# First attention of a two-layer block: a third PSUM bank for q and k, first scores among the last transposes, weight splitting on GpSimd during the steps

### What is the reference?

```python
def _L0_xattn_ref(x, latents, mask, ...):      # x: context (4,77,192); latents: (4,1024,256)
    xn = layernorm(x, ln_x_g, ln_x_b)
    ln = layernorm(latents, ln_l_g, ln_l_b)
    q = ln @ Wq.T
    kv = jnp.concatenate([xn @ Wkv.T, ln @ Wlkv.T], axis=1)   # 77 + 1024 keys
    k, v = (kv[..., :INNER], kv[..., INNER:])                 # 4 heads of 64
    qn = rmsnorm(q, qn_g) * SCALE
    kn = rmsnorm(k, kn_g)
    attn = softmax(where(full_mask, qn @ kn.T, -max))
    return (attn @ v) @ Wo.T + bo

x = x + _L0_xattn_ref(ctx_768, _layernorm(x), ...)   # the change is in here
x = x + _L0_ffn_ref(_layernorm(x), ...)              # mixture of experts, top 2 of 8
x = x + _L1_xattn_ref(_layernorm(x), ctx_768, ...)
x = x + _L1_ffn_ref(_layernorm(x), ...)
```

### What was edited?

There is one PSUM bank for the transposed tile and three for projected q and k. ScalarE copies the transposed queries as well as the keys. The scores of steps 0 and 1 and their exponentials are issued in the last rounds of the tile pipeline. All eight weight pieces of a batch are split during the steps: GpSimd multiplies the piece in place by the scale, ScalarE casts it to the high part, GpSimd subtracts for the low part.

```diff
@@ -356,12 +356,13 @@
         cshift = m.sb("cshift", [M, 1])
         raw = m.sb("w_raw0", [P, 2, PIECE])
         split = m.sb("w_split0", [P, 2, 2, PIECE], F16)
+        ws = m.sb("w_scale", [P, 1])
 
         lo = m.ps("lower_banks", [P, 4, 512])
         mid = m.ps("middle_banks", [P, 2, 512])
         hi = m.ps("upper_banks", [P, 2, 512])
-        zT = [lo[:, i, 0:2 * P].rearrange("p (k t) -> p k t", k=2) for i in range(2)]
-        pqk = [lo[:, 2 + i, :] for i in range(2)]
+        zT = lo[:, 0, 0:2 * P].rearrange("p (k t) -> p k t", k=2)
+        pqk = [lo[:, 1 + i, :] for i in range(3)]
         pv = [mid[:, i, 0:D] for i in range(2)]
         t3 = hi[:].bitcast(F16).rearrange("p a (h t) -> p a h t", t=P)[:, :, 0:4, :].rearrange("p a (f n) t -> p a f n t", f=2)
         sc = lo[:].rearrange("p (s j) q -> p s j q", s=2)
@@ -376,13 +377,13 @@
 
         z_done, t1_done, e1_done, mm_done = m.sem("l_z"), m.sem("l_t1"), m.sem("l_e1"), m.sem("l_mm")
         sq_done, v_ev, ss_done, rn_done, qk_done = m.sem("l_sq"), m.sem("l_v"), m.sem("l_ss"), m.sem("l_rn"), m.sem("l_qk")
-        hi_done, lo_done, t3_done, e3_act, e3_dve = m.sem("l_hi"), m.sem("l_lo"), m.sem("l_t3"), m.sem("l_e3a"), m.sem("l_e3v")
+        hi_done, lo_done, t3_done, e3_done = m.sem("l_hi"), m.sem("l_lo"), m.sem("l_t3"), m.sem("l_e3")
         n_done, bo_done, vc_done = m.sem("l_n"), m.sem("l_bo"), m.sem("l_vc")
         s_done, e_done, pv_done = m.sem("a_s"), m.sem("a_e"), m.sem("a_pv")
         acc_done, den_done, r_done = m.sem("a_acc"), m.sem("a_den"), m.sem("a_r")
         o_done, y_done, x_done, st_done = m.sem("a_o"), m.sem("a_y"), m.sem("a_x"), m.sem("a_st")
         w_ld, w_kept = ([m.sem(f"a_{n}{i}") for i in range(2)] for n in ("w_ld", "w_kept"))
-        w_hi, w_lo = m.sem("a_w_hi"), m.sem("a_w_lo")
+        ws_known, w_scaled, w_hi, w_lo = m.sem("a_ws"), m.sem("a_w_scaled"), m.sem("a_w_hi"), m.sem("a_w_lo")
         recycle(nc, g, m)
         block = st.enter_context(nc.Block())
 
@@ -455,21 +456,22 @@
             def turn_z(first, l):
                 t, i = first + l, l % 2
                 pe.wait_ge(z_done, t + 1)
-                if l >= 2:
-                    pe.wait_ge(e1_done, t - 1)
+                if l >= 1:
+                    pe.wait_ge(e1_done, t)
                 for k in range(2):
-                    last = pe.transpose(zT[i][:, k, :], z[:, i, k * P:(k + 1) * P], g.ident[:])
+                    last = pe.transpose(zT[:, k, :], z[:, i, k * P:(k + 1) * P], g.ident[:])
                 last.then_inc(t1_done, 1)
 
             def project(first, l):
                 t, i = first + l, l % 2
+                if l >= 3:
+                    pe.wait_ge(qk_done, t - 2)
+                    pe.wait_ge(sq_done, t - 2)
                 if l >= 2:
-                    pe.wait_ge(qk_done, t - 1)
                     pe.wait_ge(v_ev, t - 1)
-                    pe.wait_ge(sq_done, t - 1)
                 pe.wait_ge(e1_done, t + 1)
                 for k in range(2):
-                    pe.matmul(pqk[i], lnT[:, i, k, :], w[:, k, 0:2 * D], start=(k == 0), stop=(k == 1))
+                    pe.matmul(pqk[l % 3], lnT[:, i, k, :], w[:, k, 0:2 * D], start=(k == 0), stop=(k == 1))
                 for k in range(2):
                     last = pe.matmul(pv[i], lnT[:, i, k, :], w[:, k, 2 * D:], start=(k == 0), stop=(k == 1))
                 last.then_inc(mm_done, 1)
@@ -479,8 +481,7 @@
                 pe.wait_ge(hi_done, t + 1)
                 pe.wait_ge(lo_done, t + 1)
                 if l >= 1:
-                    pe.wait_ge(e3_act, t)
-                    pe.wait_ge(e3_dve, t)
+                    pe.wait_ge(e3_done, 2 * t)
                 for what in range(2):
                     for part in range(2):
                         for pair in range(2):
@@ -489,11 +490,18 @@
                                                 hl[:, i, part, h:h + 2, :].rearrange("p o d -> p (o d)"), g.ident16[:])
                 last.then_inc(t3_done, 1)
 
-            def scores(b, n, fresh):
+            def scores(b, n):
                 u, k = divmod(n, KT)
                 half, pair = divmod(u, 2)
-                if not fresh:
+                if n >= 2:
                     pe.wait_ge(e_done, STEPS * b + n - 1)
+                else:
+                    pe.wait_ge(e1_done, TB * b + TB)
+                    pe.wait_ge(qk_done, TB * b + TB - 1 + n)
+                if n < TB:
+                    pe.wait_ge(e3_done, 2 * TB * b + 2 * max(n + 1, TB // 2))
+                if n == TB:
+                    pe.wait_ge(vc_done, 3 * b + 3)
                 for product, (kp, qp) in enumerate(((0, 0), (0, 1), (1, 0))):
                     for j in range(2):
                         dims = slice(j * HD0, (j + 1) * HD0)
@@ -539,17 +547,13 @@
             def body(b, more):
                 first = b * TB
                 pipeline([(lambda l: turn_z(first, l), 0, 2), (lambda l: project(first, l), 1, 2),
-                          (lambda l: turn_parts(first, l), 4, 0)])
-
-                pe.wait_ge(e3_act, first + TB)
-                pe.wait_ge(e3_dve, first + TB)
-                pe.wait_ge(vc_done, 3 * b + 3)
-                scores(b, 0, True)
+                          (lambda l: turn_parts(first, l), 4, 0), (lambda l: l >= TB - 2 and scores(b, l - TB + 2), 3, 0)])
                 for n in range(STEPS):
                     if n % 2 == 0:
-                        scores(b, n + 1, n == 0)
+                        if n:
+                            scores(b, n + 1)
                         if n + 2 < STEPS:
-                            scores(b, n + 2, False)
+                            scores(b, n + 2)
                     values(b, n)
                     u, k = divmod(n, KT)
                     if u > 0 and k == 1:
@@ -583,7 +587,7 @@
                 if l >= 2:
                     act.wait_ge(mm_done, t - 1)
                 for k in range(2):
-                    last = act.activation(lnT[:, i, k, :], zT[i][:, k, :], ACT.Identity, bias=bl[:, k:k + 1],
+                    last = act.activation(lnT[:, i, k, :], zT[:, k, :], ACT.Identity, bias=bl[:, k:k + 1],
                                           scale=gl[:, k:k + 1])
                 last.then_inc(e1_done, 1)
 
@@ -592,7 +596,7 @@
                 act.wait_ge(mm_done, t + 1)
                 if l >= 2:
                     act.wait_ge(ss_done, 2 * t - 2)
-                act.activation(sq[:, i, :], pqk[i], ACT.Square).then_inc(sq_done, 1)
+                act.activation(sq[:, i, :], pqk[l % 3], ACT.Square).then_inc(sq_done, 1)
                 act.copy(v[:, l, :], pv[i]).then_inc(v_ev, 1)
 
             def high(first, l):
@@ -602,14 +606,32 @@
                     act.wait_ge(t3_done, t - 1)
                 act.copy(hl[:, i, 0], qk[:, i]).then_inc(hi_done, 1)
 
-            def keys_out(first, l):
+            def parts_out(first, l):
                 act.wait_ge(t3_done, first + l + 1)
-                act.copy(kT[:, :, :, l * P:(l + 1) * P], t3[:, 1]).then_inc(e3_act, 1)
+                act.copy(qT[:, :, :, l * P:(l + 1) * P], t3[:, 0]).then_inc(e3_done, 1)
+                act.copy(kT[:, :, :, l * P:(l + 1) * P], t3[:, 1]).then_inc(e3_done, 1)
 
             def weight_high(b, q):
-                act.wait_ge(w_ld[q % 2], 16 * (TB // 2) * b + 16 * (q // 2) + 16)
                 act.wait_ge(w_kept[q % 2], 16 * (TB // 2) * b + 16 * (q // 2) + 16)
-                act.mul(split[:, q % 2, 0, :], raw[:, q % 2, :], WS).then_inc(w_hi, 1)
+                act.wait_ge(w_scaled, TB * b + q + 1)
+                act.copy(split[:, q % 2, 0, :], raw[:, q % 2, :]).then_inc(w_hi, 1)
+
+            def exponentials(b, n):
+                u, k = divmod(n, KT)
+                if k in (2, 6):
+                    weight_high(b, 2 * u + (k == 6))
+                act.wait_ge(s_done, STEPS * b + n + 1)
+
+
+                if n >= 4:
+                    u4, k4 = divmod(n - 4, KT)
+                    act.wait_ge(pv_done, STEPS * b + n - 3)
+                    act.wait_ge(acc_done, TB * (UNITS * b + u4) + max(k4, 1))
+                r = rows(k)
+                if n == TB:
+                    act.wait_ge(vc_done, 3 * b + 3)
+                bias = g.shift[:, B:B + 1] if k < TB else cshift[:]
+                act.activation(pr[0:r, n % 4], sc[0:r, n % 2], ACT.Exp, bias=bias).then_inc(e_done, 1)
 
             def head(first):
                 gain_and_shift(first, 0)
@@ -620,24 +642,10 @@
             def body(b, more):
                 first = b * TB
                 pipeline([(lambda l: high(first, l), 3, 0), (lambda l: gain_and_shift(first, l), 0, 2),
-                          (lambda l: squares(first, l), 1, 2), (lambda l: keys_out(first, l), 4, 0),
-                          (lambda l: l % 2 and weight_high(b, l // 2), 4, 0)])
-                for n in range(STEPS):
-                    k = n % KT
-                    if k == 5:
-                        weight_high(b, 4 + n // KT)
```

(59 more changed lines are left out.)

### What does the profiler show before the change?

How to read it: one execution, slowest core, us unless ns; L and a number is a source line. 1 busy time by engine, 2 the same in 40 slices (tenths; PEclk the granted TensorE clock), 3 DMA queues, 4 the chain that set the end, 5 groups by cost and what they waited for, 6 DMA issues and landing times. The chain is left out here.

```text
span 1810.7 us, 39194 instructions
## 1 busy us (share of the span) xinstructions
PE 1554.4 (86%) x12604; PEld 1143.3 (63%) x12605; DVE 1110.4 (61%) x1945; ACT 824.6 (46%) x1516; POOL 706.7 (39%) x521
## 2 busy tenths in 40 slices
PE   4798798897977599999999994899978599999996
PEld 1433334234337478888888881777768478888885
DVE  4687787787868634444554441888868744444443
ACT  1563654645633355555554440566754322222221
POOL 2401303104000125555554431677760045556554
PEclk9899899898985799999999995799995799999998
DMA  4321311322228245555542222200006243333333
GB/s 134 111 71 47 123 62 46 116 69 97 67 89 279 90 148 139 139 139 139 136 116 46 45 34 52 70 25 24 25 1 233 86 134 61 58 58 59 60 59 44
DMA packets 104311, 159.85 MB, mean 88 GB/s; under 512 B 10810, under 2 KB 69998, under 8 KB 104110
## 3 DMA queue, kind: packets, MB, share of 16 engines
q1 hardware_dynamic: 73007, 117.52, 19.9%
q0 software_dynamic: 29952, 40.91, 12.9%
q10 hardware_dynamic: 1279, 0.46, 0.1%
HBM read 91.49 MB, written 67.37 MB: 88 GB/s over the span
## 5 line engine op out<-in xcount | busy, mean ns | idle before, releaser
L1243 PE MATMUL e_ph<-e_zTt,weights_a 128*128 128x256 f16 x3744 | 426.7, 275 | 29.9 <-issue 27.5
L1243 PEld LDWEIGHTS e_ph<-e_zTt,weights_a 128*128 x3744 | 361.6, 98 | 94.6 <-issue 50.4
L1376 DVE TENSOR_TENSOR e_hl<-e_h,e_hh 128x512 f16<-128x512 f32 x156 | 104.5, 690 | 230.7 <-ACT e_hh L1342 230.7
L1197 POOL DMA_INDIRECT e_zt<-token_parts,slot_token x156 | 163.4, 1048 | 210.6 <-issue 198.8
L1328 ACT ACTIVATE e_h<-e_ph,e_b 128x256 f32<-128x256 f32 x312 | 130.6, 470 | 234.9 <-PE e_ph L1243 157.5
L1207 POOL DMA_INDIRECT token_rows<-e_ysb,slot_token x78 | 148.2, 1900 | 208.9 <-DVE e_ysb L1393 194.7
L1257 PE MATMUL e_pyt<-weights_b,e_hh 128*128 x1248 | 210.7, 273 | 0.7 <-DVE e_ysb L1393 0.7
L640 ACT ACTIVATE probs<-lower_banks,shift 128x1024 f32<-128x1024 f32 x128 | 137.5, 1110 | 92.1 <-PE lower_banks L500 91.7
L1207 POOL DMA_INDIRECT out_dram<-e_ysb,slot_token x78 | 124.4, 1595 | 131.0 <-DVE e_ysb L1397 107.4
L1257 PE MATMUL e_pyt<-weights_b,e_hl 128*128 x624 | 170.1, 273 | 0.0
L1367 DVE SCALAR_TENSOR_TENSOR e_g<-e_ph,e_h 128x512 f32<-128x512 f32 x78 | 53.9, 691 | 173.8 <-PE e_ph L1243 173.8
(11 more groups left out here) (228 smaller groups left out, 2847.0 us busy)
## 6 DMA issues: line engine op xcount, KB each, us to landing
weight_parts<-w_split SPq DMA_DIRECT2D x32, 512.0 KB, 3.3
weights_a<-weight_parts SPq DMA_DIRECT2D x16, 1024.0 KB, 7.5
x_sb<-in_u SPq DMA_DIRECT2D x24, 512.0 KB, 5.1
weight_parts<-x_sb SPq DMA_DIRECT2D x24, 512.0 KB, 3.4
w_raw<-in_w1T SPq DMA_DIRECT2D x16, 512.0 KB, 4.4
w_raw<-in_w2T SPq DMA_DIRECT2D x16, 512.0 KB, 4.7
weights_b<-weight_parts SPq DMA_DIRECT2D x8, 1024.0 KB, 9.5
token_parts<-x_sb SPq DMA_DIRECT2D x8, 1024.0 KB, 5.3
```

Source lines behind the costliest of these rows:

```text
L1197: pool.indirect_dma_start(zt[:, i % 2, c, :], None, g.zrows, at).then_inc(ld[i % 2], 16)
L1243: last = pe.matmul(ph[:, q, f, :], up_w(wp, e, k, 2 * q + f), zTs[:, s, 2 * zp + k, :], start=(n == 0), stop=(n == 5))
L1376: dve.tensor_tensor(hl[:, s, 2 * q:2 * q + 2, :], src[:, q % 2], hh[:, s, 2 * q:2 * q + 2, :], ALU.subtract).then_inc(lo_done, 1)
```

### What were the times without the change?

| | us |
|---|---|
| median of three runs | 1812.97 |
| the profiled execution's own time | 1812.47 |
| its span | 1810.7 |
| busy over the span: TensorE matmul / VectorE / ScalarE / GpSimd | 1554.4 / 1110.4 / 824.6 / 706.7 |
| second batch, projection, 165.5 to 207 us: TensorE / VectorE / ScalarE / GpSimd busy | 30.43 / 31.84 / 21.95 / 19.87 |
| second batch, steps, 207 to 290 us: the same | 77.94 / 64.51 / 46.11 / 0.92 |

### What was predicted before the run?

It took VectorE and two banks to pace the projection and TensorE to bound the steps; 7 us a batch gained (28 us), less 2 us a batch (8 us), gave 1793 us, range 1775 to 1813.

### Faster or slower?

New time over old: 1.0121, so slower.

The median is 1839.36 us (1831.47 to 1840.3, four runs) against 1813.28 us before (four runs). The ratio is 1.0121, 95% interval 1.0096 to 1.0145: slower, with an interval wholly above 1; between the medians lie 26 us. The profiled execution took 1831.47 us, with a span of 1829.8 us, and is the shortest of the four.

What follows compares the result with a forecast made beforehand.

Steps and rivals of the forecast that it cites:

- GpSimd's sixteen operations cost 2 us a batch net: Score steps: sixteen GpSimd operations, 30 us a batch, delay some VectorE sums; net loss 2 us a batch, 8 us in all.
- The steps are bound by TensorE, so VectorE has room: Score steps of the first attention: TensorE sets the time, busy 77.9 of 83 us a batch, VectorE only 64.5.
- The scores among the last transposes bring 4 us a batch: End of projection: first two scores and exponentials fill the last two rounds of casts, transposes and copies; about 4 us a batch.
- All tiles near 3.6 to 3.8 us: Projection: without splits, with third bank and ScalarE's query copy, every tile follows at this pace; about 3 us a batch gained.
- 7 us a batch come from all gains together: Projection: faster tiles (about 3 us) and early scores (about 4 us) together gain 7 us a batch, 28 us in all.
- Splits taken out of the pipeline are saved: Projection: with the split gone, two tiles a batch lose 1.3 us and one 0.4 us, about 3 us.
- The way to the other side: Score steps: GpSimd's work pushes VectorE past TensorE, steps grow 10 us a batch against 7 gained; about 1825 us, slower 0.10.

### Why was the prediction wrong?

I forecast 1793 us (1775 to 1813) and 80% for faster; the kernel takes 1839 us. In the profiles, all in the first attention, the three terms of the forecast came out like this, on average of its four batches: 3 us gained by the pace of the tiles, measured 1.1; 4 us gained by the early scores, measured 2.6; 2 us lost behind the first exponential, measured 10.2. The steps of the argument, one by one:

- **"GpSimd's sixteen operations cost 2 us a batch net" failed, and it decides the sign.** The forecast knew that GpSimd and VectorE hold each other up and that GpSimd would be busy for 30 us a batch (it was 39), but took it that much of this falls beside reciprocals and idle time. The reciprocals did stay at 3.36 us, but the sums (32 in a batch, where the forecast counted 33 and more) did not keep their length. With GpSimd's two operations cut from 1024 columns to 8, and all casts, transfers and waits kept, the kernel took 1795.75 us in place of 1839.36: the data that GpSimd streams costs 43.6 us, 10.9 us a batch. This is the main cause of the measured outcome. That it is the data and not the length: with GpSimd's operations replaced by powers of 10 columns, about as long (2.1 us an operation), the time was 1795.64 us. Net of what VectorE is spared it is still 7 us a batch: with all eight pieces split at the same places on VectorE the kernel took 1811.16 us, 28 us less than on GpSimd.
- **What it does on VectorE.** The 112 accumulations grow from 136.8 us to 184.5 us, one from 1222 to 1647 ns on average and up to 3042 ns; the gain multiplications in the tile pipeline from 13.6 to 20.2 us, and the low parts of q and k from 21.9 (in the kernel with 8 columns) to 25.6 us. That is 58.0 us more on VectorE, while the 32 subtractions taken from it were 39.0 us. So giving the subtractions away cost VectorE 19 us more than it spared, in places that matter: in one batch the last six accumulations took 9.33 us in place of 7.5, and TensorE stood still for 3.1 us behind them.
- **What the forecast left out: ScalarE and TensorE wait for the stretched scales.** GpSimd is delayed as well, a scale from 1.89 up to 4.06 us, and ScalarE's cast of a piece stands ahead of exponentials. It waited 22.3 us for scales in the four batches, up to 5.6 us at a time, and TensorE's score matmuls stood idle for 28.6 us, 21.5 of them for exponentials; before the change it was 2.9 us, none of it for an exponential. With the powers of 10 columns ScalarE's waits were 2.7 us. TensorE's clock fell too: in the first attention it was busy for 426.0 us at a granted clock of 0.90, and in the kernel with 8 columns for 412.2 us at 0.94, with the same matmuls.
- **"The steps are bound by TensorE, so VectorE has room" was true of the sum and not of the places.** VectorE had 64.5 us of work in 83, but its 3.36 us reciprocal leaves a backlog of sums each unit, and the next denominators and exponentials wait for it: these waits for sums were 5.7 us in the four batches before and 16.1 us after. Moving the first scales behind the second exponential brought the gain multiplication back to 0.42 us and took 1844.78 us. The accumulations were busy for 5.7 us more and ScalarE waited 16.5 us more for scales; which of the two made it slower is open.
- **"The scores among the last transposes bring 4 us a batch" held without the collision only.** From the last tile's normalisation to the first exponential it was 6.9 us before, 4.3 in the changed kernel, where the gain multiplication in between is stretched from 0.42 to 2.07 us, and 2.7 us in the kernel with 8 columns. So the term is 4.3 us a batch by itself, and 2.6 us of it are left in the change.
- **"All tiles near 3.6 to 3.8 us", for 3 us a batch, failed for the last three tiles of each batch.** The first five follow each other at 3.7 to 3.8 us, the last three at 4.08 us, since GpSimd's power took 2.02 us in place of 1.65 where it began within VectorE's subtraction. With the weight part of the change alone, two banks and the query copy on VectorE, the last tiles took 3.72 us too. Tiles without a split took 3.7 us before as well, and nearly all of it is one chain between two engines: 0.69 us normalising, 0.42 us gain, 0.68 us summing of the next tile, 0.17 us scaling and 1.65 us power on GpSimd, 3.6 us. The third bank doesn't shorten that chain; what went was the split in the pipeline. And the forecast took batch two for all: it had two tiles of 5 us, the other three batches had one each. From the mark to the last tile's normalisation batch two gained 2.7 us, the four together 4.5 us, 1.1 a batch.
- **"7 us a batch come from all gains together" was too large.** The third bank, the query copy on ScalarE and the early scores without the weight part took 1800.96 us, a gain of 12.8 us or 3.2 us a batch. With VectorE's subtractions gone as well and GpSimd at 8 columns, it is 17.3 us against the 1813.04 us beside it, 4.3 us a batch, where 28 us in all were forecast.
- **"Splits taken out of the pipeline are saved" was charged too cheaply in the steps.** Even on VectorE, all eight pieces in the steps took 1811.16 us, 10.2 us more than with four of them left in and behind the tile pipeline.
- **The way to the other side was named but given too little weight.** I gave it 1825 us, from 10 us a batch lost in the steps and 7 gained. The loss was 10.2 us a batch behind the first exponential, as it said; the 1839 us need the smaller gain of 3.8 us as well.

The Trainium skill has the rule, in "GPSIMD Engine Reference", section Specifications: GpSimd's SBUF interfaces are shared with VectorE, with contention against VectorE instructions that have two SBUF inputs or run in a 2-port mode. The traces here agree: the accumulation with two SBUF inputs goes from 1222 to 1647 ns.

### What carries over to other kernels?

Before work is moved from VectorE to GpSimd, count which of VectorE's operations in that stretch read two operands from SBUF: for each GpSimd operation that streams a large tile there, expect one of them to last longer by up to the whole GpSimd operation, and put that into the sum beside what VectorE is spared. Look too for an engine that waits for the GpSimd operation in the order of its own work, as ScalarE did here. Look at where VectorE is behind (after a long reciprocal, at the end of a loop), not at its busy share. When a change has several parts, the parts can be worth taking singly: here banks and early scores alone gained 12.8 us, and the weight split on GpSimd alone lost 34.3 us.

### What did the runs show of the hardware?

- The delay comes in pieces of up to the other engine's whole instruction, and both ways. A VectorE multiplication of 0.42 us that started 0.10 us after a GpSimd scale took 2.07 us, and GpSimd's scale took from 1.89 to 4.06 us, its subtraction from 2.12 to 4.24 us. GpSimd's power of 8 columns took 2.02 us in place of 1.65 where it began within a VectorE subtraction of two SBUF operands.
- An operation that reads PSUM with one SBUF operand was not delayed: the 0.69 us normalisation at 189.28 us ran beside a 0.74 us GpSimd addition (189.20 us) at its usual length. Nor was the reciprocal, which reads PSUM: 3.36 us, beside a scale of 2.06 and a subtraction of 2.13 us on GpSimd.
- GpSimd's power of 10 columns, about 2.1 us, delayed nothing: accumulations 1223 ns on average.
- TensorE runs at its lower clock for longer in the first steps. The first eight value products of the second batch took 3.26 us, 0.41 us each, in the changed kernel and 2.25 us before the change; eight in the full-clock stretch took 1.94 us, 0.24 us each. The granted clock from 200 to 220 us was 0.66 (0.74 in the kernel before), a mix of the 1.2 and 2.4 GHz levels. TensorE had waited 3.07 us for the last transposes just ahead. In the kernel with GpSimd's short-data powers all value products were busy for 148.5 us against 142.9 us before, but TensorE's whole work in the first attention for 411.3 us against 415.5, so no net loss shows there.
